# A recurrent layer with its skewed columns copied into a ring and its two row chains staggered

**Profiler page.** The page is one execution under the profiler, slowest core; times in us unless marked ns, Lnnn a source line. Parts: engine busy times, 40 slices in busy tenths (PEclk is TensorE's granted clock), DMA queues, the critical chain, the costliest instruction groups (busy, mean ns, idle before and its releaser), DMA issues.

```text
span 1606.9 us, 21152 instructions; the slowest of 8 cores (1593.1 to 1606.9 us)
## 1 busy us (share of the span) xinstructions
PE 1335.8 (83%) x7320; PEld 984.9 (61%) x7320; DVE 842.3 (52%) x3106; ACT 694.8 (43%) x1950; POOL 182.6 (11%) x221
## 2 busy tenths in 40 slices
PE   0696985735799999492999999999999999999883
PEld 0232332333544433192899999999888888877772
DVE  4334212545644532221444555666677777777773
ACT  0111211407244122131555556666666656666663
POOL 0120110003411111000100000000000000000000
PEclk9997997776799999755999999999999999999996
DMA  9698896959754467599030030110300301202103
GB/s 196 158 263 230 195 314 169 267 110 195 153 132 126 112 176 202 102 195 166 1 53 1 1 53 1 27 28 1 53 1 1 53 1 19 35 1 34 20 1 52
DMA packets 250634, 156.62 MB, mean 97 GB/s; under 512 B 142272, under 2 KB 242176, under 8 KB 250496
## 3 DMA queue, kind: packets, MB, share of 16 engines
q1 hardware_dynamic: 238912, 120.67, 36.0%
q0 software_dynamic: 10368, 34.09, 7.8%
q10 hardware_dynamic: 1248, 0.52, 0.2%
HBM read 70.56 MB, written 50.59 MB: 75 GB/s over the span
## 4 chain that ended last, share of the span: by engine, by line
PE 30%; DVE 13%; ACT 7%; SPq 4%; issue 3%; DMA 1%; POOLq 0%; POOL 0%
PE sums_ls L1151 20%; PE sums_ls L1163 10%; DVE fc_ls L1248 5%; SPq L1094 4%; DVE ig_ls L1255 3%; ACT chunk_ls L1191 3%; DVE cell_ls L1261 3%; ACT gate_ls L1202 2%; DVE hid_ls L1271 2%; ACT chunk_ls L1194 1%; DMA img_ls<-x 1%; ACT tc_ls L1206 0%; DVE cell_ls L1281 0%; DVE hid_ls L1277 0%; SPq L1098 0%
## 5 line engine op out<-in xcount | busy, mean ns | idle before, releaser
L1151 PE MATMUL sums_ls<-img_ls,wx 128*128 128x128 f32 (+20 forms) x2784 | 614.8, 383 | 35.5 <-DMA img_ls<-x 35.5
L1151 PEld LDWEIGHTS sums_ls<-img_ls,wx 128*128 128x128 f32 (+1 forms) x2784 | 516.8, 213 | 69.0 <-issue 35.7
L1202 ACT ACTIVATE gate_ls<-sums_ls,bias 128x128 f32<-128x128 f32 (+24 forms) x976 | 259.2, 320 | 226.6 <-PE sums_ls L1163 220.6
L352 PE MATMUL cps_l<-xb_l,wf_l 128*64 128x512 f32 x744 | 342.3, 614 | 0.0
L1163 PE MATMUL sums_ls<-hid_ls,wh 128*128 128x128 f32 (+26 forms) x1952 | 294.7, 292 | 31.7 <-DVE hid_ls L1271 26.0
L1163 PEld LDWEIGHTS sums_ls<-hid_ls,wh 128*128 128x128 f32 x1952 | 270.7, 204 | 72.4 <-DVE hid_ls L1271 55.9
L1248 DVE SCALAR_TENSOR_TENSOR fc_ls<-gate_ls,cell_ls 64x128 f32<-64x128 f32 (+24 forms) x488 | 149.5, 306 | 296.0 <-ACT gate_ls L1202 290.5
L1271 DVE SCALAR_TENSOR_TENSOR hid_ls<-gate_ls,tc_ls 64x128 f32<-64x128 f32 (+24 forms) x976 | 217.7, 223 | 20.7 <-ACT tc_ls L1206 6.8
L500 ACT ACTIVATE oc_l<-cps_l,nb_l 128x512 f32<-128x512 f32 x128 | 86.4, 687 | 328.6 <-PE cps_l L352 236.9
L1206 ACT ACTIVATE tc_ls<-cell_ls 64x128 f32<-64x128 f32 (+24 forms) x488 | 128.1, 263 | 159.8 <-DVE cell_ls L1261 156.8
L350 PE MATMUL cps_l<-xa,wf_l 128*64 128x512 f32 x384 | 184.0, 628 | 10.0 <-ACT oc_l L500 6.7
(11 more groups left out here) (155 smaller groups left out, 645.9 us busy)
## 6 DMA issues: line engine op xcount, KB each, us to landing
x<-oc_l SPq DMA_DIRECT2D x252, 128.0 KB, 4.2
xb_l<-xa POOLq DMA_DIRECT2D x64, 258.0 KB, 4.9
xb_l<-xa_l POOLq DMA_DIRECT2D x64, 258.0 KB, 4.8
img_ls<-x SPq DMA_DIRECT2D x16, 1024.0 KB, 21.3
out_dram<-chunk_ls SPq DMA_DIRECT2D x32, 512.0 KB, 9.5
xa<-in_x_dram SPq DMA_DIRECT2D x32, 256.0 KB, 11.9
xa_l<-in_x_dram SPq DMA_DIRECT2D x32, 256.0 KB, 11.2
xa<-x SPq DMA_DIRECT2D x8, 1024.0 KB, 14.9
```

What stands on the lines that cost most here:

```text
L352: ins = nc.tensor.matmul(cps[2 * C:P, b], wf[u][:, dw], copy_b[:, :, dw:dw + W], **f)
L1151: nc.tensor.matmul(sums[:, c, t % 2, k, a - r0:b - r0], tile(wx[half], k)[used], x, start=a == r0, stop=turn + 1 < times)
L1202: nc.scalar.activation(gate[k][:, r0:r1], sums[:, c, t % 2, k, 0:r1 - r0], ACT.Tanh, bias=bias[:, k:k + 1]).then_inc(gates_ready[k][c], 1)
```

**Timings so far.**

- time, median of 3 (lowest to highest): 1614.21 us (1613.03 to 1619.06)
- span of the profiled execution, slowest core: 1606.9 us
- spans of the 8 cores: 1593.1 to 1606.9 us
- busy over the span: TensorE, VectorE, ScalarE, GpSimd: 83%, 52%, 43%, 11%
- first and last hidden product (line 1163): 685.2 us, 1581.9 us
- first product of the recurrent phase; first input product: 676.13 us; 683.42 us
- busy in 780 to 1000 us: TensorE, VectorE, ScalarE: 220.00, 115.20, 127.27 of 220 us, clock 1.00
- busy in 1200 to 1400 us: TensorE, VectorE, ScalarE: 189.84, 146.21, 124.16 of 200 us, clock 0.98
- mean step, steps 128 to 233 (1131.7 to 1502.2 us) and steps 234 to 255: 3.5 us, 3.7 us
- gate (1202), mean at 128 rows and at 60: 362 ns, 313 ns
- tanh of the cell (1206), at 128 rows and at 80: 309 ns, 271 ns
- hidden state (1271), each of its two copies, at 128 rows and at 60: 282 ns, 215 ns
- new part (1255) and new cell (1261) at 128 rows: 287 ns, 277 ns
- halving for the output (1191, 1194) of 512 elements, each: 1092 ns, 1098 ns

**Task.**

```python
rows = jnp.arange(h)
cols = rows[:, None] + jnp.arange(w)[None, :]
skewed = jnp.zeros((b, c, h, 2 * w - 1), x.dtype).at[:, :, rows[:, None], cols].set(x)
i2s = jnp.einsum('oc,bchy->bohy', W2, skewed) + b2[None, :, None, None]
xs = jnp.moveaxis(i2s[:, :, :, :w], 3, 0)
def step(carry, xt):
    pc, ph = carry
    ph_shift = jnp.pad(ph, ((0, 0), (0, 0), (1, 0)))[:, :, :-1]
    s2s = jnp.einsum('oc,bch->boh', W1_prev, ph_shift) + jnp.einsum('oc,bch->boh', W1_cur, ph) + b1[None, :, None]
    g = xt + s2s
    o, f, i = sigmoid(g[:, 0:bo]), sigmoid(g[:, bo:2 * bo]), sigmoid(g[:, 2 * bo:3 * bo])
    gg = jnp.tanh(g[:, 3 * bo:4 * bo])
    nc = f * pc + i * gg
    nh = o * jnp.tanh(nc)
    return ((nc, nh), nh)
```

**Modification.**

- GpSimd (`skew_low`), and for the rows from 128 on ScalarE (`skew_high`), copy the skewed column of each step into a ring `xs` of 8 columns, all on the lower 64 partitions; partition 64 holds ones. TensorE takes the input products from this ring, with one weight tile of 65 rows whose last row holds bias and mean, instead of from the image with two.
- A chain's input products are made once, for its own rows, into the same bank at every step; before, the widths were padded up to 128 and for the first chain made twice while `rows(t)` is at most 128. While there is one chain, three other products (`keep_warm`) follow them.
- Two chains from step 56 on instead of 24, and the second is finished in the next step's order: its tanh after the first chain's first gate, its hidden state after the first chain's `old_state`.
- Gates are sigmoids, and the tanh of the gate is made from a sigmoid; the halving is gone, and GpSimd adds hidden state and image in two halves of 64 partitions. The first gate tile, the cell's new part and its tanh lie in PSUM.
- The image is loaded in five parts of rows, each half of the image by one 64-partition transfer per part from its own queue.

```diff
 T = 8
-LATE = 16
-ALONE = 32
+ALONE = 64
 BATCH = 4
-PAD = T
-WX = PAD + W
 HALF = H // 2
-PART = 32
+PARTS = (0, 8, 32, 64, 96, 128)
 CW = 32
 CHUNKS = STEPS // CW
-RING = 2 * BATCH
+RING = 24
+XRING = 8
+LAG = 4
+FILL = 3
 LOW, HIGH = slice(0, NB * C), slice(NB * C, 2 * NB * C)
+ONE = NB * C
 GATES = ((1, 2), (0, 3))
...
-        img = sb("img", [P, (HALF + 1) * WX])
+        img = sb("img", [P, (HALF + 2) * W])
         chunk = sb("chunk", [P, 2, HALF, CW])
         hid = sb("hid", [P, RING, H + 1])
-        gate = [sb(f"gate{k}", [P, H]) for k in range(2)]
-        cell, fc, ig, tc = (sb(n, [NB * C, H]) for n in ("cell", "fc", "ig", "tc"))
-        st = sb("st", [P, 2])
-        ones = sb("ones", [P, HALF, PAD])
-        veps, root, inv, half_, scl = (sb(n, [P, 1]) for n in ("veps", "root", "inv", "half", "scl"))
-        sums = ctx.enter_context(nc.psum_tensor("sums_ls", [P, 2, 2, 2, 512], F32))
-        through = sums[:, 0, 0, 1]
+        xs = sb("xs", [P, XRING, H])
+        gate1 = sb("gate1", [P, H])
+        cell, fc = (sb(n, [NB * C, H]) for n in ("cell", "fc"))
+        st = sb("st", [NB * C, 2])
+        ones = sb("ones", [NB * C, 1, 1])
+        veps, root, inv, half_, scl = (sb(n, [NB * C, 1]) for n in ("veps", "root", "inv", "half", "scl"))
+        sums = ctx.enter_context(nc.psum_tensor("sums_ls", [P, 2, 2, 512], F32))
+        gate0 = ctx.enter_context(nc.psum_tensor("gate0_ls", [P, 2, 512], F32))
+        work = ctx.enter_context(nc.psum_tensor("work_ls", [NB * C, 2, 4, HALF], F32))
+        through = gate0[:, 0]
...
-            return min(HALF, (n + 1) // 2 + lead) if t >= first_of[1] else n
+            return min(HALF, CW * (t // CW) // 2 + 16) if t >= first_of[1] else rows(t)
...
+        def load_half(eng, half):
+            for k in range(len(PARTS) - 1):
+                rows_in = slice(PARTS[k], PARTS[k + 1])
+                rows_of = slice(HALF * half + PARTS[k], HALF * half + PARTS[k + 1])
+                eng.dma_start(cells[both[half], rows_in], src.rearrange("g c h w -> (g c) h w")[:, rows_of]).then_inc(img_loaded[k], 16)
...
+            def tile(w, k, rows_of):
+                return w[rows_of, k].rearrange("p a b o -> p (a b o)")
+            nc.tensor.matmul(through[ONE:ONE + 1, 0:4 * NB * C], st[:, 0:1], wx[LOW].rearrange("p k a b o -> p (k a b o)"),
+                             start=True, stop=True).then_inc(mean_through, 1)
...
             def input_sums(c, t):
-                r0 = border(t) if c else 0
-                r1 = max(r0 + width(c, t), HALF if t >= LATE else 0)
-                r1 = H if r1 > HALF else r1
...
-                times = 2 if c == 0 and rows(t) <= HALF else 1
-                for turn in range(times):
-                    for k in range(2):
-                        for half in range(2):
-                            a, b = max(r0, HALF * half), min(r1, HALF * (half + 1))
-                            if a >= b:
-                                continue
-                            x0 = (a - HALF * half) * (WX - 1) + PAD + t - HALF * half
-                            x = img[used, x0:x0 + (b - a) * (WX - 1)].rearrange("p (r w) -> p r w", w=WX - 1)[:, :, 0]
-                            nc.tensor.matmul(sums[:, c, t % 2, k, a - r0:b - r0], tile(wx[half], k)[used], x,
-                                             start=a == r0, stop=turn + 1 < times)
+                _, r0, r1 = chains(t)[c]
+                pe.wait_ge(xs_low, t + 1)
+                if r1 > HALF and t >= HALF:
+                    pe.wait_ge(xs_high, t + 1 - HALF)
+                for k in range(2):
+                    if t > first_of[c]:
+                        pe.wait_ge(gates_ready[k][c], done(c, t) - 1)
+                    ins = nc.tensor.matmul(sums[:, c, k, 0:r1 - r0], tile(wx, k, slice(0, ONE + 1)), xs[0:ONE + 1, t % XRING, r0:r1],
+                                           start=True, stop=False)
+                if c == len(chains(t)) - 1:
+                    ins.then_inc(xs_used, 1)
+            def keep_warm():
+                for k in range(FILL):
+                    nc.tensor.matmul(sums[:, 1, k % 2, 0:2 * NB * C], tile(wh, k % 2, slice(0, P)), tile(wh, 0, slice(0, P)),
+                                     start=True, stop=True)
             for t in range(STEPS):
                 for c, r0, r1 in chains(t):
+                    input_sums(c, t)
+                    if t < first_of[1] and t:
+                        keep_warm()
                     pe.wait_ge(hid_ready[0], done(0, t))
                     if t > first_of[1] and (c == 1 or border(t) > border(t - 1)):
                         pe.wait_ge(hid_ready[1], done(1, t) - 1)
                     for k in range(2):
-                        nc.tensor.matmul(sums[:, c, t % 2, k, 0:width(c, t)], tile(wh, k), hid[:, (t - 1) % RING, r0:r0 + width(c, t)],
+                        nc.tensor.matmul(sums[:, c, k, 0:r1 - r0], tile(wh, k, slice(0, P)), hid[:, (t - 1) % RING, r0:r1],
                                          start=False, stop=True).then_inc(sums_ready[k][c], 1)
-                for c, _, _ in chains(t + 1) if t + 1 < STEPS else []:
-                    input_sums(c, t + 1)
...
+            def open_gate(k, c, t, r0, r1):
+                to = gate0[:, c, 0:r1 - r0] if k == 0 else gate1[:, r0:r1]
+                act.wait_ge(sums_ready[k][c], done(c, t))
+                nc.scalar.activation(to, sums[:, c, k, 0:r1 - r0], ACT.Sigmoid).then_inc(gates_ready[k][c], 1)
+            def cell_tanh(c, t, r0, r1):
+                act.wait_ge(cell_ready[c], done(c, t))
+                nc.scalar.activation(work[:, c, 0, 0:r1 - r0], cell[:, r0:r1], ACT.Tanh, scale=2.0).then_inc(tanh_ready[c], 1)
+            def skew_high(t):
+                n = t - HALF + 1
+                if n == 1:
+                    for k in range(len(PARTS) - 1):
+                        act.wait_ge(img_loaded[k], 32)
+                if t >= XRING:
+                    act.wait_ge(xs_used, t - XRING + 1)
+                x0 = t - HALF
+                x = img[HIGH, x0:x0 + n * (W - 1)].rearrange("p (r w) -> p r w", w=W - 1)[:, :, 0]
+                nc.scalar.activation(xs[LOW, t % XRING, HALF:HALF + n], x, ACT.Copy).then_inc(xs_high, 1)
             for t in range(STEPS):
-                m, tau = t // BATCH, t % BATCH
-                for c, r0, r1 in chains(t):
-                    for k in range(2):
-                        act.wait_ge(sums_ready[k][c], done(c, t))
-                        nc.scalar.activation(gate[k][:, r0:r1], sums[:, c, t % 2, k, 0:r1 - r0], ACT.Tanh,
-                                             bias=bias[:, k:k + 1]).then_inc(gates_ready[k][c], 1)
-                for c, r0, r1 in chains(t):
-                    act.wait_ge(cell_ready[c], done(c, t))
-                    nc.scalar.activation(tc[:, r0:r1], cell[:, r0:r1], ACT.Tanh, scale=0.5).then_inc(tanh_ready[c], 1)
-                if m and tau < 2:
-                    halve(m - 1, tau)
-            for half in range(2):
-                halve(STEPS // BATCH - 1, half)
+                two = t >= first_of[1]
+                a = chains(t)[0]
+                moved = t > first_of[1] and border(t) > border(t - 1)
+                if moved:
+                    cell_tanh(1, t - 1, *chains(t - 1)[1][1:])
+                open_gate(0, a[0], t, *a[1:])
+                if t > first_of[1] and not moved:
+                    cell_tanh(1, t - 1, *chains(t - 1)[1][1:])
+                open_gate(1, a[0], t, *a[1:])
+                cell_tanh(0, t, *a[1:])
+                if t + 3 >= HALF and t + 3 < STEPS:
+                    skew_high(t + 3)
+                if two:
+                    open_gate(0, 1, t, *chains(t)[1][1:])
+                    open_gate(1, 1, t, *chains(t)[1][1:])
+            cell_tanh(1, STEPS - 1, *chains(STEPS - 1)[1][1:])
         @block.vector
         def _(dve):
...
+            one = slice(ONE, ONE + 1)
+            v.tensor_tensor(wx[one].rearrange("p k a b o -> p (k a b o)"), brow[one].rearrange("p k a b o -> p (k a b o)"),
+                            through[one, 0:4 * NB * C], ALU.subtract).then_inc(ready, 1)
...
                 dve.wait_ge(gates_ready[0][c], i)
-                v.scalar_tensor_tensor(out=fc[:, now], in0=gate[0][LOW, now], scalar=1.0, in1=cell[:, now],
-                                       op0=ALU.add, op1=ALU.mult)
+                v.tensor_tensor(fc[:, now], gate0[LOW, c, 0:r1 - r0], cell[:, now], ALU.mult).then_inc(old_ready[c], 1)
...
-                v.scalar_tensor_tensor(out=ig[:, now], in0=gate[0][HIGH, now], scalar=1.0, in1=gate[1][HIGH, now],
+                v.scalar_tensor_tensor(out=work[:, c, 1, 0:r1 - r0], in0=gate1[HIGH, now], scalar=-0.5, in1=gate0[HIGH, c, 0:r1 - r0],
                                        op0=ALU.add, op1=ALU.mult).then_inc(parts_ready[c], 1)
...
                 now, i = slice(r0, r1), done(c, t)
+                dve.wait_ge(old_ready[c], i)
```

(159 more changed lines are left out.)

53 lines of the change are left out of this document (12 added, 41 removed).

**Estimate beforehand.** Bound: the first chain's round with the other chain's hidden state inside. Load to 762 us, 36 single steps of 2.4 to 848, 200 of 3.0 to 1448, store 25, unprofiled 7 to 12: 1485 us, range 1430 to 1570.

**Outcome.** Slower: a run takes 1.4% more time than it did.

The changed kernel takes 1633.47 us (median of 4 runs, 1632.97 to 1634.16) against 1613.62 us before (4 runs, 1609.97 to 1619.06). The ratio is 1.0136, with a 95% interval of 1.0112 to 1.0159: 1.4% slower. The changed kernel's profiled execution spans 1631.2 us on the slowest core, 1622.4 to 1631.2 us over the eight.

The account below looks back on a forecast made before the run.

Parts of the forecast that it names:

- a wide step's eight input instructions: Input products of a wide step on TensorE: from 2.02 to about 1.36 us, the cost of eight contiguous ones.
- its way to the slower side: Narrower unpadded products bring back clock 0.50 through two-chain steps: about 5 us a step, 1870 us; slower at all 0.10.
- The round through the engines: First chain's round with one hidden state of the other chain inside: 3.4 us at 128 rows, 2.6 at 33.
- the same list: At 128 rows: products 0.45, gate 0.36, old 0.3, other hidden 0.6, new and cell 0.6, tanh 0.4, hidden 0.6 us.
- GpSimd would no longer hold up VectorE: Hold-ups of VectorE by GpSimd's add (0.8 us, 1.07 for 0.28) vanish, as VectorE reads one operand from PSUM.
- step 20 and not 16 would wait for the load: Image load still ends near 762 us; by then step 20 instead of 16 is reached.
- The end of the sum: After the 200 two-chain steps end at 1448 us, the last store adds 25 and unprofiled runs 7 to 12.

**Why the prediction was wrong.**

**What decided it.** The change made TensorE's products both lower (input products over 65 rows, not 128) and narrower (only as wide as their chain, not padded), and the granted clock was then 0.50 in every window of the recurrence from 680 to 1603 us, where in the kernel before it was 0.91 to 1.00 in every one from 760 to 1500 us. With the same instructions in the same order, but all input products over 128 rows and padded to 128 columns, and the last chain's hidden products padded too, the kernel took 1523.3 us instead of 1633.47, and the clock was 0.97 instead of 0.50 in 1000 to 1100 us. That is the main cause of the measured slowdown: 110 us lost to the clock, where with the clock up the new schedule is 90 us faster than the kernel before.

**The step that failed** is the central one: that a wide step's eight input instructions would fall from 2.02 us to 1.36, what eight hidden instructions of 128 contiguous columns had taken in the kernel before at a clock of 1.00 (1500 to 1520 us), and that the bound would thereby pass from TensorE to the first chain's round through the engines. Four of them took 1.10 us at 0.50 in the changed kernel, where half of 1.36 was forecast, and the chain that ended last lay on TensorE for 50% of the span and on VectorE for 3%. The prediction had the event as its way to the slower side, and in the right form: that narrow products without padding bring back the 0.50 clock of the load. It gave all slower outcomes a chance of 0.10, and this one a time of 1870 us. The chance was too small. The profile before held a warning that was read only as a risk: in the steps before step 16, whose products were of 32 columns and the input ones over 64 rows, TensorE was busy 20 of 20 us at 0.50 (700 to 720 us), and in the later steps, padded and over 128 rows, it had 1.00 (780 to 1000 us). The prediction took up the columns of this and not the rows. The time was too high because an instruction at 0.50 took less than the 0.3 us that was assumed: at 1001 us 16 of them filled 3.42 us, 0.21 each, and the steps took 3.54 us from step 56 to 127 and 3.91 from 200 to 247, not 5.

**Rows and width each did little alone.** With the input products put back to 128 rows alone the kernel took 1625.6 us, the clock up only from step 200 on. With the padding alone it took 1608.56 us in a single run, the clock up only before step 56. Singly they gave 8 and 25 us, together 110. In steps 56 to 127 each alone left the clock at 0.50 and the step at the changed kernel's 3.54 us, and both together made it 2.97. Giving the kernel before 64 rows instead of 128 in the input products of its upper image half, widths untouched, cost it 312 us (a single run). In the last eight steps both chains of the changed kernel are 128 wide without padding, and its clock is still 0.50 (1593 to 1603 us); with nothing but the rows added it was 0.93 in 1550 to 1600 us, so there the rows decide. Why fewer rows and columns bring the clock down, these runs do not show.

The clock did not follow how busy the engine was. In 1000 to 1100 us TensorE was busy 97 of 100 us in the changed kernel, at 0.50, and 75 of 100 us in the one with products both over 128 rows and padded, at 0.97: these lower and narrower products kept the engine busy in the profile's records without lifting its clock.

**The round through the engines** was mis-sized as well, which only the kernel with products both over 128 rows and padded can show, as it has the clock up. For single-chain steps I had 2.4 us; there they took 2.38 ((842.4 - 766.4) / 32). For the 200 two-chain steps I had 3.0 us on average, 2.6 at 33 image rows and 3.4 at 128; there they took 3.30 ((1475.9 - 842.4) / 192), 2.97 from step 56 to 127 and 3.67 from 200 to 247. Its timeline shows one round (start us, duration us), from the hidden state of the first chain to the next:

```profile
1402.69 0.58 DVE L1259 TENSOR_TENSOR hid_ls<-gate_ls,work_ls 64x128 f32<-64x128 f32 x2 [0.41 <-ACT work_ls L1167]
...
1403.32 0.71 PE L1147 MATMUL sums_ls<-hid_ls,wh 128*128 128x128 f32 x4 [0.48 <-DVE hid_ls L1259]
...
1403.85 0.26 ACT L1163 ACTIVATE gate_ls<-sums_ls 128x128 f32<-128x128 f32 x1 [0.53 <-PE sums_ls L1147]
...
1404.15 0.27 DVE L1235 TENSOR_TENSOR fc_ls<-gate_ls,cell_ls 64x128 f32<-64x128 f32 x1
1404.27 0.26 ACT L1167 ACTIVATE work_ls<-cell_ls 64x105 f32<-64x105 f32 x1 [0.16 <-DVE cell_ls L1248]
...
1404.62 0.53 DVE L1259 TENSOR_TENSOR hid_ls<-gate_ls,work_ls 64x105 f32<-64x105 f32 x2 [0.20 <-ACT work_ls L1167]
1405.18 0.30 DVE L1241 SCALAR_TENSOR_TENSOR work_ls<-gate_ls 64x128 f32<-64x128 f32 x1
...
1405.58 0.28 DVE L1248 TENSOR_TENSOR cell_ls<-work_ls,fc_ls 64x128 f32<-64x128 f32 x1
...
1405.90 0.27 ACT L1167 ACTIVATE work_ls<-cell_ls 64x128 f32<-64x128 f32 x1 [1.19 <-DVE cell_ls L1248]
...
1406.28 0.58 DVE L1259 TENSOR_TENSOR hid_ls<-gate_ls,work_ls 64x128 f32<-64x128 f32 x2 [0.41 <-ACT work_ls L1167]
```

From 1402.69 to 1406.28 are 3.59 us. The instructions, with the hidden products counted up to the gate that reads them, make 3.02 of it (0.58 + 0.53 + 0.26 + 0.27 + 0.53 + 0.30 + 0.28 + 0.27); I had 3.3 for the same list, which I rounded up to 3.4. The other 0.57 us are handoffs: 0.20 idle before the other chain's hidden state, whose tanh had ended at 1404.53, and 0.03 to 0.11 at each of six more. My list had room for 0.1 us of them. From step 128 to 247 the new schedule with the clock up needs 3.50 us a step, and the kernel before needed 3.52. Of its 79.0 us of lead at step 247, 75.7 were there by step 127, in the narrower steps, where the kernel before was bound by its padded products (TensorE busy 100 of 100 us in 1000 to 1100 us, at 1.00).

**What held.** I had taken it that GpSimd would no longer hold up VectorE. The longest instruction of VectorE's `old_state` (old cell times forget gate) went from 1.098 us to 0.283, with GpSimd busy 388.9 us in place of 182.6. In the kernel before, where both of its inputs lay in SBUF, 57 of its 488 instructions took over 0.4 us, and every one of them overlapped an addition of GpSimd; in the changed kernel, with one input in PSUM, none of 456 took over 0.283 us, though 92 of them ran wholly inside such additions. That the inputs' place in memory is the reason was my assumption, and it was not run by itself. Not every hold-up vanished: the copy of the cell state into new rows, every eighth step, took at most 0.168 us before and up to 1.16 in the changed kernel, where GpSimd was making an addition from 1580.89 us on:

```profile
1581.23 1.16 DVE L1266 COPY cell_ls<-cell_ls 64x7 f32<-64x7 f32 x1
```

All 31 such copies took 10.6 us instead of 5.1, with 11 of them over 0.4 us, each while GpSimd worked; that is small beside the loss to the clock.

That step 20 and not 16 would wait for the load held too: TensorE stood idle before it, but only until 751.5 us and not until 762, and step 23 came at 765.4 us against 780.7 before. The end of the sum was taken too long: the span ended 18 us after the last hidden state, not 25, and the runs without the profiler took 2 us more than the span, not 7 to 12.

**What to carry to other kernels.**

Padding that looks like waste can be what holds TensorE's clock, as it was here together with the rows (0.97 with both and 0.50 without, in 1000 to 1100 us): before narrowing products or cutting their contraction rows, look at which stretches of the profile before had 0.50 while the engine was busy, and ask whether the change makes the rest look like them. Adding rows of zero weights took no further instruction and, together with 128-column products, made a kernel of the same 6560 TensorE instructions 7% faster (1523.3 against 1633.47 us). In a recurrence, sum the round with its handoffs, not only its instructions.

**What the runs showed of the hardware.**

- Rows that only meet zero weights changed the granted clock: the added rows hold ones against zeros, and with them the clock of the padded kernel went from 0.50 to 0.98 in 1100 to 1200 us.
- The clock both rose and fell within the recurrence: 0.50 up to 1400 us and 0.97 after 1500 in the kernel with 128 rows and no padding, 1.00 before step 56 and 0.50 from 860 us on in the padded one with 65 rows.
- At 0.50 four instructions of fp32 hidden products took about the same for 9 columns as for 128: 1.00 us at 686 us and 1.06 at 1504 us. Narrowing to the chain's own rows therefore bought next to nothing while the clock was down: steps 56 to 127 took 3.54 us with 65 rows whether padded or not.
